# ScalarE alone copies the turned columns in every attention, and the count and bias loads move

### What is the reference?

```python
# first network, 4 layers, 4 heads of 128
scores = jnp.einsum('ehd,ehd->eh', q[src], k[dst])
smax = jax.ops.segment_max(scores, src, num_segments=N)
ex = jnp.exp(scores - smax[src])
denom = jax.ops.segment_sum(ex, src, num_segments=N)
attn = ex / denom[src]
out = jax.ops.segment_sum(attn[:, :, None] * v[dst], src, num_segments=N)
...
# third network, 8 heads of 64, bias per edge and head
s = jnp.einsum('ehd,ehd->eh', q[src], k[dst]) / np.sqrt(D) + att_bias
m = jax.ops.segment_max(s, src, num_segments=n)
p = jnp.exp(s - m[src])
agg = jax.ops.segment_sum(alpha[:, :, None] * v[dst], src, num_segments=n)
```

### What was edited?

VectorE's copy (`take_blocks`) goes, and ScalarE copies all five pairs of blocks. Beside it: the first two tiles of the counts are loaded from both tables and added on VectorE, while the sums in DRAM begin with the third tile; the first sixteen scatters write instead of adding; the order in which stacked keys are made and moved changes, and where the doubled queries of the second tile are sent and split; the bias load of the second tile waits until they are there; and part of the split rows moves in the arena, so that more of the first bias tile is loaded early.

```diff
+SUM_ORDER = [*range(2, NT), 0, 1]
-STACK_ORDER = [(1, 0), (1, 1), (0, 0), (1, 2), (0, 1), (0, 2)]
+STACK_ORDER = [(1, 0), (1, 1), (0, 0), (0, 1), (1, 2), (0, 2)]
...
+        CWS = [view(r + k * D, SK, D).bitcast(BF16) for k in (1, 0)]
+        SPLIT_WORDS = r + D - aR; r += 2 * D
...
-        CWS = [view(r + k * D, SK, D).bitcast(BF16) for k in range(2)]; r += 2 * D
-        SPLIT_WORDS = r - aR
...
+                if L == 0:
+                    wait(sp, S["grp_done"], t("grp_done"))
+                    for k in range(2):
+                        sp.wait_ge(S[f"counted{k}"], 16 * EC // 2)
+                    for i in range(2):
+                        load_tile(sp, LCO[:, i, :], odd_rows[i], f"lct_in{i}")
...
+                if i == 1:
+                    sp.wait_ge(S["q_in1"], 64)
                 words = slice(0, SPLIT_WORDS if i == 0 else N * BH)
                 load_tile(sp, BIA[(i + 1) % 2].rearrange("p d h -> p (d h)")[:, words], bia_rows[i][:, words], f"bia_in{i % 2}")
...
+                    if g < 2:
+                        o = gp.indirect_dma_start(out=table, out_offset=where, in_=NGRP[:, k:k + 1], in_offset=None,
+                                                  bounds_check=N * N + E - 1, oob_is_err=False)
...
-            for i in range(NT):
-                if i >= 2:
-                    gp.wait_ge(S[f"cnt_sum{i % 2}"], 16 * (i // 2))
+            for n, i in enumerate(SUM_ORDER):
+                if n >= 2:
+                    gp.wait_ge(S[f"cnt_sum{i % 2}"], 16 * (n // 2))
+                if i < 2:
+                    gp.wait_ge(S[f"lct_in{i}"], 64)
                 gp.dma_start(cnt_rows[i], odd_rows[i], accum_op=ALU.add, max_dma_last_dim=4 * N).then_inc(S[f"cnt_sum{i % 2}"], 16)
...
             move_keys(3)
-            move_keys(4)
-            gp.wait_ge(S["k_moved1"], 16 * KC * 3)
             gp.wait_ge(S["k_moved0"], 16 * KC * 2)
             double_queries(1)
+            move_keys(4)
             move_keys(5)
...
-                    wait(v, S[f"lct_in{i % 2}"], t(f"lct_in{i % 2}"), 32 * (i // 2 + 1))
+                    wait(v, S[f"lct_in{i % 2}"], t(f"lct_in{i % 2}"), 32 * (i // 2 + 2))
+                    if i < 2:
+                        step(v.tensor_tensor(c, c, LCO[:, i, :], ALU.add))
...
-                def take_blocks(n):
-                    wait(v, S["t_done"], t("t_done"), n + 1)
-                    if n >= 2:
-                        wait(v, S["pv_done"], t("pv_done"), n - 1)
-                    v.tensor_copy(pairs(PT[:, n % 2, :])[:, 0:2, :], halves(n % 2)[:, 0:2, :]).then_inc(S["t_out_d"], 1)
...
-                    if 1 <= n <= steps:
-                        take_blocks(n - 1)
...
-                    if third and n % heads == 3 and n < steps - heads:
+                    if third and n % heads == (3 if n >= heads else 5) and n < steps - heads:
                         double_parts(t, n // heads + 1)
...
-                        act.activation(pairs(PT[:, m % 2, :])[:, 2:5, :], halves(m % 2)[:, 2:5, :], ACT.Copy).then_inc(S["t_out_a"], 1)
+                        act.activation(pairs(PT[:, m % 2, :]), halves(m % 2), ACT.Copy).then_inc(S["t_out_a"], 1)
...
-                        if heads == BH and h == 2 and i + 1 < NT:
+                        if heads == BH and h == (2 if i else 4) and i + 1 < NT:
                             double_parts(t, i + 1)
...
-                        wait(pe, S["t_out_d"], t("t_out_d"), n - 1)
...
-                    wait(pe, S["t_out_d"], t("t_out_d"), n + 1)
```

More of the change, by code:

```diff
@@ L96, in build @@
         LC = view(aLC, P, 2, N)
+        LCO = view(aPT, P, 2, N)
         PR = view(aP, P, 2, N)
@@ L247, in build @@
             q_hi k_hi q_parts k_parts k_moved0 k_moved1 q_in0 q_in1 x2_saved x_back pre_stats pre_std pre_rstd pre_rows w0_in w1_in w2_in w3_in col_in gb_in gb_used qbs_ready grp_done out_a out_d upd_done x_upd
-            lct_in0 lct_in1 bia_first bia_in0 bia_in1 s_done max_ready negmax p_ready t_done t_out_a t_out_d pv_done o_ready oT_done oT_out
+            lct_in0 lct_in1 bia_first bia_in0 bia_in1 s_done max_ready negmax p_ready t_done t_out_a pv_done o_ready oT_done oT_out
             deg_clip deg_sqrt dinv_ready dinv_out dinv_in cnt_in0 cnt_in1 cnt_in2 none_ready vs_ready ct_done ct_out ct_saved0 ct_saved1 ctd_in dense_ready x_saved w4_in w5_in yT_hi oT_hi hi_ready w_ready
@@ L271, in att_stage @@
             n = heads * NT
-            stage(name, s_done=n, max_ready=n, negmax=n, p_ready=n, t_done=n, t_out_a=n, t_out_d=n, pv_done=n,
+            stage(name, s_done=n, max_ready=n, negmax=n, p_ready=n, t_done=n, t_out_a=n, pv_done=n,
                   o_ready=NT, oT_done=NT, oT_out=NT, **more)
@@ L281, in build @@
             logs = dict(lc_pre=NT, lc_log=NT, lc_ready=NT, lc_saved0=8 * NT, lc_saved1=8 * NT) if L == 0 else {}
-            att_stage(f"att.{L}", 4, w3_in=16, hi_ready=1, w_ready=1, oT_hi=NT, lct_in0=16 * NT, lct_in1=16 * NT, **logs)
+            att_stage(f"att.{L}", 4, w3_in=16, hi_ready=1, w_ready=1, oT_hi=NT, lct_in0=16 * NT + (0 if L else 32), lct_in1=16 * NT + (0 if L else 32), **logs)
             stage(f"wo.{L}", w4_in=16, w5_in=16, hi_ready=2, w_ready=1, upd_done=NT, x_upd=NT)
@@ L419, in _ @@
                 if L == LAYERS - 1:
+                    for k in range(2):
+                        sp.wait_ge(S[f"cnt_sum{k}"], 16 * NT // 2)
                     load_counts(0)
@@ L471, in _ @@
             wait(sp, S["yT_out"], at("qkv2")("yT_out"))
+            wait(sp, S["cws_ready"], at("qkv2")("cws_ready"))
             load_tile(sp, BIA[1].rearrange("p d h -> p (d h)")[:, SPLIT_WORDS:], bia_rows[0][:, SPLIT_WORDS:], "bia_first")
@@ L545, in _ @@
                 for k in range(G * g, G * g + G):
-                    gp.indirect_dma_start(out=(cnt_odd if g % 2 else cnt_tab)[:, :], out_offset=bass.IndirectOffsetOnAxis(ap=WIDX[:, k:k + 1].bitcast(U32), axis=0),
-                                          in_=NGRP[:, k:k + 1], in_offset=None, bounds_check=N * N + E - 1, oob_is_err=True,
-                                          compute_op=ALU.add).then_inc(S[f"counted{g % 2}"], 16)
+                    table, where = (cnt_odd if g % 2 else cnt_tab)[:, :], bass.IndirectOffsetOnAxis(ap=WIDX[:, k:k + 1].bitcast(U32), axis=0)
+                    if g < 2:
+                        o = gp.indirect_dma_start(out=table, out_offset=where, in_=NGRP[:, k:k + 1], in_offset=None,
+                                                  bounds_check=N * N + E - 1, oob_is_err=False)
+                    else:
+                        o = gp.indirect_dma_start(out=table, out_offset=where, in_=NGRP[:, k:k + 1], in_offset=None,
+                                                  bounds_check=N * N + E - 1, oob_is_err=True, compute_op=ALU.add)
+                    o.then_inc(S[f"counted{g % 2}"], 16)
             for k in range(2):
                 gp.wait_ge(S[f"counted{k}"], 16 * EC // 2)
-            for i in range(NT):
-                if i >= 2:
-                    gp.wait_ge(S[f"cnt_sum{i % 2}"], 16 * (i // 2))
+            for n, i in enumerate(SUM_ORDER):
[3 more added lines that the diff above has]
+                    gp.wait_ge(S[f"lct_in{i}"], 64)
                 gp.dma_start(cnt_rows[i], odd_rows[i], accum_op=ALU.add, max_dma_last_dim=4 * N).then_inc(S[f"cnt_sum{i % 2}"], 16)
@@ L1490, in load_counts @@
             def load_counts(t, i):
-                act.wait_ge(S[f"cnt_sum{i % 2}"], 16 * (i // 2 + 1))
-                if i >= 2:
+                if i < 2:
+                    for k in range(2):
+                        act.wait_ge(S[f"counted{k}"], 16 * EC // 2)
+                else:
+                    act.wait_ge(S[f"cnt_sum{i % 2}"], 16 * (i // 2))
                     wait(act, S["max_ready"], t("max_ready"), 4 * (i - 1))
@@ L1991, in _ @@
                 wait(pe, S["oT_out"], t("oT_out"))
-                wait(pe, S["t_out_d"], t("t_out_d"))
                 turn = cond_norm(at(f"n2.{L}"), CWS[1], alone=False)
```

### What does the profiler show before the change?

The page is one execution under the profiler, slowest core; times in us unless marked ns, Lnnn a source line. Parts: engine busy times, 40 slices in busy tenths (PEclk is TensorE's granted clock), DMA queues, the critical chain, the costliest instruction groups (busy, mean ns, idle before and its releaser), DMA issues.

```text
span 3186.5 us, 41655 instructions
## 1 busy us (share of the span) xinstructions
PE 2842.1 (89%) x16876; PEld 2332.2 (73%) x16876; DVE 1712.8 (54%) x3312; ACT 1122.3 (35%) x1646; POOL 819.4 (26%) x596
## 2 busy tenths in 40 slices
PE   2787719999999999999999999999999699999998
PEld 2676519987889877899778997664548588886754
DVE  7896216667455475555654555524054477775332
ACT  0013216644355442454423554302023344443310
POOL 4888851012224420144120442110001100000000
PEclk9999959999999999999999999999999799998999
DMA  7432259761011111111110112520022665643130
GB/s 231 73 67 34 21 90 319 266 235 47 5 45 35 37 28 36 36 34 26 47 36 28 34 27 71 138 64 13 19 93 69 140 144 141 142 105 111 35 94 32
DMA packets 132765, 258.64 MB, mean 81 GB/s; under 512 B 82853, under 2 KB 85334, under 8 KB 126848
## 3 DMA queue, kind: packets, MB, share of 16 engines
q1 hardware_dynamic: 31905, 157.49, 17.9%
q0 software_dynamic: 94592, 72.52, 11.1%
q10 hardware_dynamic: 6078, 25.97, 2.2%
HBM read 163.39 MB, written 90.15 MB: 80 GB/s over the span
## 4 chain that ended last, share of the span: by engine, by line
PE 69%; DVE 13%; POOL 7%; issue 6%; DMA 3%; ACT 3%; ACTq 0%; POOLq 0%; DVEq 0%; SPq 0%
PE banks L1855 11%; PE banks L1755 8%; PE banks L1844 6%; PE banks L1931 5%; DVE arena L1060 4%; PE banks L1764 4%; PE banks L1766 3%; PE banks L1765 3%; PE banks L1774 3%; PE banks L1775 3%; PE banks L1776 3%; POOL cnt_odd L546 3%; PE banks L1822 2%; PE banks L1824 2%; PE banks L1823 2%
## 5 line engine op out<-in xcount | busy, mean ns | idle before, releaser
L1855 PE MATMUL banks<-arena 125*125 125x128 f32 (+1 forms) x4800 | 565.0, 274 | 0.0
L1855 PEld LDWEIGHTS banks<-arena 125*125 125x125 f32 x4800 | 549.2, 190 | 0.0
L1060 DVE CUSTOM_DVE_ANT_0 arena<-banks,arena 125x1250 f32<-125x1250 f32 x240 | 427.5, 1781 | 5.0 <-issue 4.7
L1844 PE MATMUL banks<-arena 125*125 125x125 f32 x2400 | 312.4, 279 | 120.8 <-ACT arena L1610 120.5
L571 POOL DMA_INDIRECT bia_tab<-arena x160 | 199.0, 1244 | 835.3 <-DVE arena L1034 792.7
L1844 PEld LDWEIGHTS banks<-arena 125*125 125x125 f32 x2400 | 290.6, 194 | 124.9 <-ACT arena L1610 124.9
L1603 ACT ACTIVATE arena<-banks 125x750 f32<-125x750 f32 x240 | 190.9, 795 | 507.8 <-PE banks L1844 503.8
L1610 ACT ACTIVATE arena<-arena 125x1250 f32<-125x1250 f32 x240 | 320.9, 1337 | 81.7 <-DVE arena L1063 81.2
L1755 PE MATMUL banks<-arena 128*125 128x512 f32 (+1 forms) x640 | 268.6, 571 | 5.7 <-DVE arena L967 3.2
L566 POOL DMA_INDIRECT arena<-bia_tab,arena x160 | 201.3, 1258 | 138.1 <-DMA bia_tab<-arena 95.4
L1968 PE MATMUL banks<-arena 125*125 125x25 bf16 (+1 forms) x1280 | 154.8, 262 | 88.7 <-DVE arena L1134 88.2
(11 more groups left out here) (275 smaller groups left out, 5204.7 us busy)
## 6 DMA issues: line engine op xcount, KB each, us to landing
bia_tab<-arena POOLq DMA_DIRECT2D x9, 5000.0 KB, 62.8
arena<-bia_tab SPq DMA_DIRECT2D x9, 4375.0 KB
arena<-in_w SPq DMA_DIRECT2D x32, 1024.0 KB, 5.0
arena<-lc_tab SPq DMA_DIRECT2D x30, 546.9 KB
arena<-key_dram SPq DMA_DIRECT2D x19, 500.0 KB, 4.1
cnt_tab<-arena ACTq DMA_DIRECT2D x1, 6187.5 KB, 28.1
cnt_odd<-arena ACTq DMA_DIRECT2D x1, 6187.5 KB, 42.4
cnt_tab<-cnt_odd POOLq DMA_DIRECT2D x10, 610.4 KB, 8.9
```

The lines of the kernel that those rows point to most:

```text
L1060: v.tensor_tensor_reduce(out=pairs(PR[:, n % 2, :]), in0=halves(n % 2), in1=add, scale=1.0, scalar=-3.0e38, op0=ALU.add, op1=ALU.max, accu ...
L1844: o = pe.transpose(hv[:, j // 2, (j % 2) * P:(j % 2 + 1) * P], PR[:, n % 2, j * P:(j + 1) * P], IDENT[0:P, 0:P])
L1855: o = pe.matmul(bank(6 + i % 2)[:, h * dh:(h + 1) * dh], PT[:, n % 2, j * P:(j + 1) * P], V[:, j, h * dh:(h + 1) * dh], start=(j == 0), st ...
```

### What were the times without the change?

| | |
|---|---|
| the profiled execution's own time | 3188.36 us |
| its span | 3186.5 us |
| TensorE (PE) busy | 2842.1 us, 89% |
| VectorE (DVE) busy | 1712.8 us, 54% |
| ScalarE (ACT) busy | 1122.3 us, 35% |
| VectorE's maximum, L1060 | 240 times, mean 1781 ns |
| VectorE's copy of 500 turned columns, L1069 | 240 times, mean 679 ns |
| ScalarE's copy of 750 turned columns, L1603 | 240 times, mean 795 ns |
| ScalarE's exponential of 1250 columns, L1610 | 240 times, mean 1337 ns |
| TensorE's turn, L1844 | idle before it 120.8 us, of which 120.5 released by L1610 |
| TensorE's product, L1855 | idle before it 0.0 us |

### What happened to the run time?

New time over old: 0.9854, so faster.

The changed kernel takes 3138.22 us (median of four runs, 3134.79 to 3139.52) against 3183.66 us for the kernel before, run beside it: the ratio is 0.9854, 95% interval 0.9837 to 0.9871, which is 46.5 us of 3184.

What follows compares the result with a forecast made beforehand. It took a ring of VectorE and TensorE to pace the third attention, and TensorE to lead in the layers. Sum: 3183.5 - 22 (copy) - 11 (start) - 6 (counts) + 4 (layers) = 3148 us, range 3122 to 3172.

Steps and rivals of the forecast that it cites:

- a ring: Third attention: VectorE's maximum and copy and TensorE's scores set the 4.94 us step; without the copy about 4.55 us remain.
- The sum's step: Third attention: 0.35 us by 75 steps, some 26 us, less about 4 us where ScalarE also doubles queries.
- That attention's start: Third attention's start: 26.00 us wait for second tile's queries; holding the bias load back gains 11 us, despite later first scores.
- Loading both tables of counts and adding them on VectorE: First layer's attention: replaces waits of 8.83 us for the summed tables and 7.94 us for the load; gains 6 us.
- the first sixteen scatters, which write in place of adding: Sixteen plain scatters, where VectorE was said to pace GpSimd: they bring nothing.
- The layers lose 4 us: Layers' attention: TensorE leads, so the copy gains nothing; merges and logarithms on ScalarE may cost 4 us.
- The rival: Layers: ScalarE's copy before exponential becomes the ring; 160 steps lose 0.54 us each, 86 us, giving 3231 us; slower: chance 0.07.
- counts and layers together: First layer's count tables and the layers' attention: 6 us gained by the loads, 4 us lost on ScalarE.

### Why was the prediction right, and where its terms were not?

The kernel became 46 us faster (ratio 0.9854), within the range that was given (3122 to 3172 us) and 10 us beyond the 3148 us that were named. The main cause is in the third attention: 24.1 us came in 76 of its steps, since VectorE's copy no longer delays TensorE's scores, and 18.7 us at its start, between its first and its fourth turn, since a large bias load is held back until a few small copies have landed.

- *In that attention VectorE's maximum, VectorE's copy and TensorE's scores wait for one another in a ring that sets the pace of a step; taking the copy out gives 26 us, less 4 where ScalarE also doubles queries.* Right. With the third attention's copy alone moved the kernel was 23.5 us faster (ratio 0.9926), TensorE's idle time ahead of the scores fell from about 16 us to zero, and a step went from 4.93 to 4.63 us. The sum's step was off: it took 0.35 us for 75 steps, though its own two step times, 4.94 and 4.55 us, lie 0.39 apart; 0.30 were measured, with the steps that double queries in it, and TensorE's wait in those steps came to 3.9 us, as allowed. ScalarE's copy of 1250 columns took 1.21 us, less than the 1337 ns that were allowed, and ended before the maximum.
- *That attention's start waits 26 us for copies of queries that land beside the large bias load; holding the load back gives 11 us.* The mechanism was right and the size, which was taken without a working, too small: 18.7 us by the trace. The prediction allowed for first scores that start later; they did, by 3.1 us, but the queries then landed 4 us after their issue, not 26, and the steps ran through. It had no term for TensorE's clock, which is 4.1 of the 18.7 us: without the long idle time the next step ran at a granted clock of 1.00 in place of 0.50. Without the hold the changed kernel had a ratio of 0.9935, so the hold carries some 26 us there; the hold alone in the kernel before gave 0.9928.
- *Loading both tables of counts and adding them on VectorE gives 6 us; the first sixteen scatters, which write in place of adding, give nothing.* This step failed. It held that VectorE paces GpSimd early on. But GpSimd issued the scatters back to back from the 46th microsecond, 0.30 us apart, so cheaper ones bring the landing of the last one forward, from 438.9 to 429.1 us. With the scatters adding again and the loads as changed, the first layer's first turn came at 464.18 us, against 453.83 changed and 464.60 before: scatters 10.3 us, loads 0.4. Four loads side by side took 14.53 us, where the sum and one load had taken 8.83 and 7.94, and the addition on VectorE (1.47 us) took most of the rest. The total at this place was 10.8 us where 6 were named; by the times of the whole kernel the writing scatters are worth 5 us (ratio 0.9870 without them), with overlapping intervals.
- *The layers lose 4 us, where ScalarE also has merges and logarithms.* The place was right, the size too small: with the shared copy put back there the ratio was 0.9825 against 0.9854, 9 us. In the first layer 6.3 us go, in the eight tiles whose logarithms and table loads make ScalarE the engine that the others wait for; 4.3 us more go in the other three layers, and no wait was found that accounts for them. The rival, a loss of 0.54 us in each of 160 steps, did not happen, as other steps leave ScalarE idle: the changed kernel's copy still waited 442.9 us in all for the turns, of both attentions. So the layers' half of the stated change costs time, and the gain comes from its third attention and the work beside it.

In sum 23.5 us from the copy and 18.7 from the start, 10.8 from the scatters and loads, 9 lost in the layers: 44 us, against 46 measured, or 38 if the scatters count with the 5 us that the time of the whole kernel shows. Part of the nearness to 3148 us is luck: for counts and layers together the prediction had 6 less 4, 2 us, and the runs show 10.8 less 9, so that two terms that were about half the size cancelled out.

Not in this sum are 7.4 us of the trace that came at the end of the third attention, where TensorE's clock was at half before and full after, and of which 2.7 were lost again. The same fall at about the same place showed with the third attention's copy alone moved and with the hold alone, and not in the kernels that differ from the changed one by a single part. TensorE had been idle longer ahead of the last turn where it came; whether that is the cause was not tried.

### What carries over to other kernels?

An engine that is 54% busy can set the pace: look for the wait ahead of the busiest engine, and follow step by step who waits for whom until the ring closes; moving a copy of 0.68 us to an idle engine won 0.3 us a step here, and cost time where that engine was itself the one waited for in a few steps. A long wait of TensorE can cost more than its own length: here the step behind it ran at half clock and took 4.1 us longer. A small transfer that must land soon is to be issued with the large one behind it held back: a wait of one line was worth over 20 us by the ratios, both when it was added to the kernel before and when it was taken out of the changed one. A chain of waits names one way through the program only; before calling an engine paced by another, read its own timeline for idle time.

### What did the runs show of the hardware?

- A scatter of single words that adds took GpSimd 2.05 us to issue, one that writes 1.24 us, with the same indices and data; medians of the first sixteen are 2.23 and 1.26 us. The one that writes also raises no error for an index out of bounds, and no run has the one without the other.
- Copies of 125.0 KB from 64 partitions to 64 others or the same, on GpSimd's queue, landed after 2.9 us in the median, and the last of four after 26.0 and 28.5 us when the bias load of a tile (a part of 4375.0 KB and one of 507.8 KB) had been issued up to 12 us before them on SyncE's queue, in the kernel before and in the changed one without the hold; the first of the four took 14.67 and 14.89 us. The DMA engines were at a share of 1.01 then, moving 246 GB/s, as this window of the kernel before shows (the last two columns):

```profile
2470.00:2490.00 20.00, 6.25 (x25) 4.92 (x25) 8.41 (x17) 5.23 (x11) 6.73 (x13) 0.64 1.01 246
```

- With only the third attention's copy moved, TensorE's granted clock fell to 0.50 (1.2 GHz) at its last turn, after 1.45 us of idle time; at the same place in the changed kernel, after 1.29 us, it stayed at 1.00 (2.4 GHz). The last forty products took 8.50 and 4.48 us, and the instructions ahead of them were of the same kind in both. In all seven kernels it went so: it fell there after 1.45, 1.70 and 1.82 us of idle time, and stayed in the four with 1.28 to 1.30 us.
- After 14.15 us of idle time TensorE ran a turn, a product and the next scores at a granted clock of 0.50 in 8.54 us; at 1.00 the same took 4.48 us.
